# A packed first transfer, and a first group whose keys are folded apart from its values

**Trace summary.** One profiled execution on the slowest core, in us unless ns is written; L12 is line 12 of the kernel. 1 busy time (PEld: TensorE's weight loads), 2 busy tenths in 40 slices (PEclk: granted clock), 3 DMA queues, 4 the chain that ended last, 5 costly groups with the idle time before them and its releaser, 6 DMA issues. The chain is left out here.

```text
span 170.9 us, 3032 instructions; the slowest of 8 cores (167.5 to 170.9 us)
## 1 busy us (share of the span) xinstructions
PE 155.3 (91%) x1145; PEld 122.6 (72%) x1145; DVE 107.0 (63%) x209; ACT 80.2 (47%) x146; POOL 82.7 (48%) x97
## 2 busy tenths in 40 slices
PE   6489899999999969999988799979989999988993
PEld 2246697979797737779877479859977665556992
DVE  0023838666784786699897897566988774116841
ACT  3011614434252240252657779924986767153620
POOL 4002394868982399549989495043996000010000
PEclk9858999999999996999999999999999999999999
DMA  2999999999999208989500000000000000000001
GB/s 25 292 320 345 314 367 326 341 327 339 292 321 317 116 0 276 278 241 342 219 4 0 0 0 0 4 0 0 0 4 0 2 4 0 0 0 0 4 0 61
DMA packets 6897, 23.42 MB, mean 137 GB/s; under 512 B 995, under 2 KB 2147, under 8 KB 6244
## 3 DMA queue, kind: packets, MB, share of 16 engines
q1 hardware_dynamic: 6884, 23.24, 41.9%
HBM read 22.98 MB, written 0.26 MB: 136 GB/s over the span
## 5 line engine op out<-in xcount | busy, mean ns | idle before, releaser
L385 POOL TENSOR_TENSOR rowc<-rowc,bvw 128x256 f32<-128x256 f32 x32 | 24.5, 765 | 2.5
L459 PE MATMUL ps<-ring,ctxT 128*64 128x256 f32 x128 | 18.3, 431 | 2.9 <-DMA ring<-in_wgroups 2.9
L351 POOL TENSOR_TENSOR rstd<-vareps,mhalf 128x2 f32<-128x2 f32 x4 | 2.8, 701 | 34.4 <-DVE vareps L1223 22.1
L459 PEld LDWEIGHTS ps<-ring,ctxT 128*64 128x64 f32 x128 | 9.4, 152 | 9.6 <-issue 4.7
L459 PEld LDWEIGHTS ps<-kT,ring 128*128 128x128 f32 x128 | 14.9, 192 | 1.7 <-issue 1.7
L459 PE MATMUL ps<-kT,ring 128*128 128x65 f32 x128 | 15.3, 273 | 0.9 <-DVE WK_lo L1021 0.7
L379 POOL TENSOR_TENSOR bvw<-ring,consts 128x1024 f32<-128x1024 f32 x8 | 15.6, 1949 | 0.4
L359 POOL TENSOR_TENSOR w_lo<-ring,w_hi 128x2048 fp32r<-128x2048 f32 x3 | 14.3, 4758 | 0.8 <-ACT w_hi L902 0.6
L871 ACT ACTIVATE kv_raw<-ps 128x512 f32<-128x512 f32 x8 | 4.8, 595 | 20.2 <-PE ps L459 20.2
L1195 DVE TENSOR_REDUCE mx<-ps 128x2 f32<-128x640 f32 x16 | 13.0, 822 | 1.8 <-PE ps L459 1.4
L885 ACT ACTIVATE p_sb<-p_sb 128x520 f32<-128x520 f32 x8 | 5.1, 637 | 12.2 <-DVE p_sb L1042 12.2
(11 more groups left out here) (166 smaller groups left out, 430.4 us busy)
## 6 DMA issues: line engine op xcount, KB each, us to landing
ring<-in_wgroups SPq DMA_DIRECT2D x32, 512.0 KB, 15.1
ring<-in_wmlp SPq DMA_DIRECT2D x4, 1024.0 KB, 10.3
l1w<-in_l1w SPq DMA_DIRECT2D x1, 1024.0 KB, 13.2
rows_bc<-in_rows SPq DMA_DIRECT2D x4, 128.0 KB, 13.0
x_sb<-in_x SPq DMA_DIRECT2D x1, 256.0 KB, 8.5
out<-out_sb SPq DMA_DIRECT2D x2, 128.0 KB, 1.8
consts<-in_consts SPq DMA_DIRECT2D x1, 99.0 KB, 5.9
ctxT<-in_ctxT SPq DMA_DIRECT2D x1, 64.0 KB, 2.4
```

Of the source, the lines that this page charges most:

```text
L351: nc.gpsimd.tensor_tensor(rstd[:], vareps[:], mhalf[:].unsqueeze(1).broadcast_to([P, QT, 1]), ALU.pow).then_inc(sem("rstd_done"), 1)
L385: nc.gpsimd.tensor_tensor(rowc[:, g // NG], rowc[:, g // NG], bvw[:, h], ALU.add).then_inc(sem("rowc_done"), 1)
L459: return pe.matmul(o, w, r, start=start, stop=stop, **k)
```

**Old kernel.**

| what | before |
|---|---|
| time, median of 3 (lowest to highest) | 174.03 us (173.89 to 174.08) |
| time of the profiled execution | 172.96 us |
| its span, slowest of 8 cores (fastest) | 170.9 us (167.5 us) |
| TensorE busy | 155.3 us, 91% |
| VectorE, ScalarE, GpSimd busy | 107.0, 80.2, 82.7 us |
| TensorE's waits for ring weights, in total | 2.9 us |
| k, v, q or o weights of a group | 512 KB each, 32 transfers |
| x, constants, context | 256, 99, 64 KB |

**Reference program.**

```python
def _cross_attention(q_in, kv_in, wq, bq, wk, bk, wv, bv, wo, bo, bias_k, bias_v):
    kh = (kv_in @ wk + bk).reshape(b, t, H, K)
    vh = (kv_in @ wv + bv).reshape(b, t, H, K)
    kh = jnp.concatenate([kh, jnp.broadcast_to(bias_k, (b, 1, H, K))], axis=1)
    vh = jnp.concatenate([vh, jnp.broadcast_to(bias_v, (b, 1, H, K))], axis=1)
    logits = jnp.einsum('bqhk,bthk->bhqt', qh, kh) / scale
    ...
h = _layer_norm(x, ln1_scale, ln1_offset)
x = res + _cross_attention(h, xf_1, wq1, bq1, wk1, bk1, wv1, bv1, wo1, bo1, bias_k1, bias_v1)
```

**Modification.** The context, the constants and x are laid side by side on the host and come in one transfer, `early`, the first on SyncE's queue. The first keys' weights are issued by ScalarE. SyncE's next transfers are the first group's q, v and o, then the second group's four. On TensorE the residual goes first, then the keys of group 0 alone, the turn of the normalised rows, the turn of the keys (into a logit bank), the fold of the keys, the values of group 0, its logits, the turn of its values, and only then the second group.

```diff
-TURNS = [("kv", 0), ("h", 0), ("kv", 1), ...
+TURNS = [("h", 0), ("kv", 0), ("kv", 1), ...
...
-        x_sb = sb("x_sb", [P, QT, D])
-        ctxT = sb("ctxT", [P, DC, T])
+        early = sb("early", [P, DC * T + NCONST + QT * D])
+        ctxT = early[:, 0:DC * T].rearrange("p (c n) -> p c n", n=T)
+        consts = early[:, DC * T:DC * T + NCONST]
+        x_sb = early[:, DC * T + NCONST:].rearrange("p (t d) -> p t d", d=D)
...
-            sp.dma_start(ctxT[:], a["ctxT"].rearrange("(c p) n -> p c n", p=P)).then_inc(sem("ctx_in"), 16)
-            group_loads(0, "k")
-            sp.dma_start(consts[:], a["consts"]).then_inc(sem("const_in"), 16)
-            group_loads(0, "v")
-            sp.dma_start(x_sb[:], x_dram).then_inc(sem("x_in"), 16)
-            group_loads(1, "kv")
-            group_loads(0, "qo")
-            group_loads(1, "qo")
+            sp.dma_start(early[:], a["early"]).then_inc(sem("early_in"), 16)
+            group_loads(0, "qvo")
+            group_loads(1, KINDS)
...
-            def A(g):
+            def A(g, kinds="kv"):
...
-                ins.then_inc(sem("kv_mm"), 1)
+                ins.then_inc(sem("kv_mm" if kinds[-1] == "v" else "k_first_mm"), 1)
...
+            def turn_first_keys():
+                pe.wait_ge(sem("k_first_raw"), 1)
+                for i in range(PAIRS):
+                    ins = pe.transpose(ps[:, LOG, i * P:(i + 1) * P], kv_raw[:, 0, i * P:(i + 1) * P], ident[:])
+                ins.then_inc(sem("k_first_turned"), 1)
+
+            def turn_first_values():
+                pe.wait_ge(sem("kvraw_done"), 1)
+                turn_bank_free("kv", 0)
+                for i in range(PAIRS, 2 * PAIRS):
+                    ins = pe.transpose(ps[:, kv_bank(0), i * P:(i + 1) * P], kv_raw[:, 0, i * P:(i + 1) * P], ident[:])
+                ins.then_inc(sem("kvt_mm"), 1)
...
-            A(0)
             X()
-            Tkv(0); A(1); turn_norm(0)
+            A(0, "k")
+            turn_norm(0)
+            turn_first_keys()
...
-            Bk(0); Tkv(1); C(0); Bk(1); E(0)
+            Bk(0); A(0, "v"); E(0); turn_first_values(); A(1); C(0); Tkv(1); Bk(1)
...
+            act.dma_start(wring(0, "k"), a["wgroups"][0, KINDS.index("k")]).then_inc(sem("wk_in0"), 16)
             act.wait_ge(sem("pool_const"), 1)
             A_(warm_act[:], ones[:, 0:1], ACT.Exp)
-            act.wait_ge(sem("const_in"), 16)
-            kv_out(0); kv_out(1); turned_norm(0); bqk_high(0); wk_hi(0); vw_hi(0); bqk_high(1); wk_hi(1); exp(0)
+            act.wait_ge(sem("k_first_mm"), 1)
+            A_(kv_raw[:, 0, 0:GH * T], ps[:, KV, 0:GH * T], ACT.Copy).then_inc(sem("k_first_raw"), 1)
+            act.wait_ge(sem("early_in"), 16)
+            turned_norm(0); bqk_high(0); wk_hi(0)
+            act.wait_ge(sem("kv_mm"), 1)
+            A_(kv_raw[:, 0, GH * T:], ps[:, KV, GH * T:], ACT.Copy).then_inc(sem("kvraw_done"), 1)
+            exp(0); kv_out(1); vw_hi(0); bqk_high(1); wk_hi(1)
...
+            def first_turned(n, bank, turned, dst, bias, made):
+                dve.wait_ge(sem(turned), 1)
+                V.tensor_tensor(dst[:, heads_of(0), 0:T], ps[:, bank, ...] + bias).then_inc(sem(made), 1)
...
-            kv_turned(0); norm_halves(0); kv_turned(1); wk_lo(0); vw_lo(0); wk_lo(1); maxima(0); less_max(0); sums(0); weights(0)
+            first_turned(0, LOG, "k_first_turned", kT, const("bk"), "kT_done")
+            norm_halves(0); wk_lo(0); maxima(0)
+            first_turned(1, kv_bank(0), "kvt_mm", vT, bvd[:], "vT_done")
+            less_max(0); kv_turned(1); vw_lo(0); sums(0); weights(0); wk_lo(1)
```

More of the change, by code:

```diff
@@ L79 @@
 WARM_BANK = (KV, FREE)
-TURNS = [("kv", 0), ("h", 0), ("kv", 1), ("kv", 2), ("p", 0), ("kv", 3), ("p", 1), ("kv", 4), ("p", 2), ("p", 3), ("kv", 5),
+TURNS = [("h", 0), ("kv", 0), ("kv", 1), ("kv", 2), ("p", 0), ("kv", 3), ("p", 1), ("kv", 4), ("p", 2), ("p", 3), ("kv", 5),
          ("h", 1), ("kv", 6), ("p", 4), ("p", 5), ("p", 7), ("h", 2)]
@@ L127, in build_program @@
         mhalf = sb("mhalf", [P, 1])
-        consts = sb("consts", [P, NCONST])
         rows_bc = sb("rows_bc", [P, len(ROWS_BC), D])
@@ L272, in build_program @@
         W_HALF = (slice(0, DC * F), slice(DC * F, DC * F + FC * D))
-        x_dram = a["x"].rearrange("(t p) d -> p t d", p=P)
         out_dram = out.rearrange("(t p) d -> p t d", p=P)
@@ L343, in _ @@
                                     pattern=[[-1, P]], channel_multiplier=1).then_inc(sem("ident_done"), 1)
-            pool.wait_ge(sem("const_in"), 16)
-            nc.gpsimd.tensor_copy(kT[:, :, T], const("biask")).then_inc(sem("bias_cols"), 1)
             def root(n):
@@ L389, in _ @@
             root(0)
+            pool.wait_ge(sem("early_in"), 16)
+            nc.gpsimd.tensor_copy(kT[:, :, T], const("biask")).then_inc(sem("bias_cols"), 1)
             query_bias(0); query_bias(1)
@@ L467, in turn_bank_free @@
                     pe.wait_ge(sem(name), each * (n + 1))
-            def A(g):
+            def A(g, kinds="kv"):
                 wait(pe, "kvraw_done", g)
-                for n, kind in enumerate("kv"):
+                for kind in kinds:
+                    n = "kv".index(kind)
                     w_in(pe, g, kind)
@@ L557, in X @@
             def X():
-                pe.wait_ge(sem("x_in"), 16)
+                pe.wait_ge(sem("early_in"), 16)
                 for qt in range(QT):
@@ L588, in _ @@
             keep_warm(WARM_UP, LOG)
-            pe.wait_ge(sem("ctx_in"), 16)
+            pe.wait_ge(sem("early_in"), 16)
             pe.wait_ge(sem("ident_done"), 1)
             pe.wait_ge(sem("pool_const"), 1)
-            A(0)
             X()
-            Tkv(0); A(1); turn_norm(0)
-            pe.wait_ge(sem("const_in"), 16)
+            A(0, "k")
+            turn_norm(0)
+            turn_first_keys()
+            pe.wait_ge(sem("early_in"), 16)
             pe.wait_ge(sem("bias_cols"), 1)
-            Bk(0); Tkv(1); C(0); Bk(1); E(0)
+            Bk(0); A(0, "v"); E(0); turn_first_values(); A(1); C(0); Tkv(1); Bk(1)
             for g in range(2, NG + 1):
@@ L1017, in kv_turned @@
                                     bias[:, heads_of(g)].unsqueeze(2).broadcast_to([P, GH, T]), ALU.add).then_inc(sem(made), 1)
+            def first_turned(n, bank, turned, dst, bias, made):
+                dve.wait_ge(sem(turned), 1)
+                V.tensor_tensor(dst[:, heads_of(0), 0:T],
+                                ps[:, bank, n * GH * T:(n + 1) * GH * T].rearrange("p (h t) -> p h t", t=T),
+                                bias[:, heads_of(0)].unsqueeze(2).broadcast_to([P, GH, T]), ALU.add).then_inc(sem(made), 1)
             def wk_lo(g):
@@ L1089, in norm_halves @@
                                     ).then_inc(sem("hTl_done"), 1)
-            dve.wait_ge(sem("const_in"), 16)
-            V.tensor_tensor(bvd[:], const("bv"), const("biasv"), ALU.subtract).then_inc(sem("bvd_done"), 1)
-            dve.wait_ge(sem("x_in"), 16)
+            dve.wait_ge(sem("early_in"), 16)
             norm_stats(0)
             norm_rows(0)
+            dve.wait_ge(sem("early_in"), 16)
+            V.tensor_tensor(bvd[:], const("bv"), const("biasv"), ALU.subtract).then_inc(sem("bvd_done"), 1)
+            first_turned(0, LOG, "k_first_turned", kT, const("bk"), "kT_done")
+            norm_halves(0); wk_lo(0); maxima(0)
             dve.wait_ge(sem("bvd_done"), 1)
-            kv_turned(0); norm_halves(0); kv_turned(1); wk_lo(0); vw_lo(0); wk_lo(1); maxima(0); less_max(0); sums(0); weights(0)
+            first_turned(1, kv_bank(0), "kvt_mm", vT, bvd[:], "vT_done")
+            less_max(0); kv_turned(1); vw_lo(0); sums(0); weights(0); wk_lo(1)
             for g in range(2, NG):
@@ L1262 @@
         "bo": np.stack([v[f"{l0}bo{n + 1}"] for n in range(LAYERS)]).reshape(1, LAYERS, D),
-        "consts": np.concatenate([packed[name] for name in CONSTS], 1),
         "rows": np.stack([v[l0 + "b_fc2"], v[l1 + "mlp_b2"], v[l1 + "kv_b"][1::2], v[l1 + "out_b"]]),
@@ L1270 @@
     shared = {k: np.ascontiguousarray(x) for k, x in shared.items()}
-    in_maps = [{**shared, "x": np.ascontiguousarray(v["x"][b]), "ctxT": np.ascontiguousarray(v["ctx_2048"][b].T),
+    consts = np.concatenate([packed[name] for name in CONSTS], 1)
+    in_maps = [{**shared, "early": np.concatenate([rows_of(v["ctx_2048"][b].T), consts, rows_of(v["x"][b])], 1),
                 "mask": np.ascontiguousarray(v["mask_BxS2_ik0"][b:b + 1])} for b in range(B)]
```

**After the run.** Change in run time: +0.74%.

The changed kernel takes 175.29 us (median of 20 runs, 173.71 to 176.13) where the kernel before, on the same chip, takes 173.65 us. The ratio is 1.0074 with a 95% interval of 1.0053 to 1.0096: slower by about 1.3 us. The ratio is formed from the fast runs of both kernels alone, so it isn't the quotient of the two medians (1.009). The profiled execution took 175.89 us, 2.9 us more than that of the kernel before (172.96 us), so the slowest cores of the two profiles show the mechanism and not its usual size. Its spans run from 167.7 us (core 2) to 174.1 us (core 5).

The account below looks back on a forecast made before the run. The prediction took the first 25 us, where arrivals and the clock hold TensorE, as the bound. Its terms, 12.8 + 0.6 + 10.4 + 1.2, put the third group's projection at 25.0 us, 0.2 later: 174.2 us, range 173.2 to 175.2.

Parts of the forecast that it names:

- slower as the likeliest outcome: Whole kernel: chances given were slower 0.38, faster 0.32, within 0.2% 0.30.
- strongest way to a slower end: First group: the sparser start keeps the clock low through the first fold and the values, ending at 175.1 us.
- the sum: Time to the third group's projection: 12.8 + 0.6 + 10.4 + 1.2 = 25.0 us, 0.2 later than before.
- The packed landing at about 7.6 us: First arrival: the packed 419 KB lands at about 7.6 us, with the keys' 512 KB flowing beside it, landing at 8.
- All still at the low clock: 12.8 us: TensorE's start: residual (2.08 us), keys (1.77) and six transposes (about 1.5) run at the low clock, until 12.8 us.
- About 1 us more: First fold and values: the cost if the clock stays low through them, giving 175.1 us.
- The earlier x buys what the exposed chain gives back: Up to the third group's projection: no wait for normalised rows, but new exposed waits; net 0.2 us later.
- What counts is when the third group's projection starts: First 25 us: only this start matters, 24.75 us before, since TensorE is busy 37.06 of 37.25 us behind it.

**Why the prediction was right, and where it was short.**

The prediction said 174.2 us, a loss of 0.2 us, in a range of 173.2 to 175.2 us, with slower as the likeliest outcome. The loss was 1.3 us. That is 174.9 us from the 173.65 us of the kernel before, just inside the range; the plain median of 175.29 us lies 0.1 us above it. The prediction's strongest way to a slower end was a clock that stays low through the first fold and the values, for 1 us more and 175.1 us in all. That this figure came so close is partly luck: in the profiled execution one core of eight did so, and in the mean of the cores the loss came from a later start and from a wait that the sum had left out.

The main cause is the keys' transfer issued beside the packed one. The packed transfer holds everything that TensorE's first products need, and 512 KB of the keys' weights, needed behind them, share the DMA engines with it: it lands 7.0 us after its issue (mean of the cores), and alone on its queue with the keys behind it after 3.9 us. With that one issue moved back, and all else of the change kept, the kernel goes from a ratio of 1.0074 to one of 0.9856. In the mean of the cores the first work then starts 2.3 us earlier (5.61 us, not 7.88) and the way to the third group's projection (group 2, counted from 0) is 1.1 us shorter. So the packing and the new order are worth 1.4% together; the parallel issue takes that away and 0.7% more.

- **"The packed landing at about 7.6 us."** Nearly right: the residual starts at 7.88 us in the mean, 6.66 to 9.55 us by core. But it was read as harmless beside the 7.29 us of before. The mean start before is 6.77 us, so the first work comes 1.1 us later. This step failed: the sum compared with the slowest core, for the start and for the 24.75 us of the third group's projection, which is 24.37 us in the mean.
- **"All still at the low clock: 12.8 us", and the rest at the full one.** As a sum it slipped by 0.15 us (7.6, 2.08, 1.77 and 1.5 make 12.95). From the first work to the third group's projection it gave 17.4 us (7.6 to 25.0); the mean of the cores is 17.0 us, and the four that start at the low clock's pace and speed up by the fold need 16.8 to 17.7 us. So it held for most cores. On the core that ended last it failed: the prediction had the full clock back by the first fold, since in the trace before it was back at 14.45 us. On that core the granted clock is 0.50 until 20 us and 0.69 in the two microseconds behind: the keys' fold takes 3.65 us, not the 1.97 us of full clock, and the third group's projection starts at 28.69 us where 25.0 us was said. With 18 warming products instead of 10 the same kernel keeps its clock, starts no earlier, needs 15.4 us in place of 17.0 us from the first work to that projection, and takes 2.6 us less.
- **"About 1 us more" for the slower way.** The mechanism is real: the slowest core needs 20.3 us from the first work to the third group's projection, where cores at full clock need 15.6 us, and the changed kernel gains 2.6 us when 18 warming products (of no use but to keep TensorE busy) in place of 10 keep its clock up. But it is not all loss by the change, since the kernel before gains 1.2 us from the same edit, and in the mean of the cores the clock costs both about as much: 17.0 against 15.4 us in the changed kernel, 17.6 against 16.3 us in the kernel before, where two cores still fell to the low clock and the later start may have shortened waits for data too.
- **"The earlier x buys what the exposed chain gives back."** Too modest. With 18 warming products the new order needs 15.4 us from the first work to the third group's projection, and the old one 16.0 us on the six cores that keep their clock: a gain of 0.6 us, as large as that of the two kernels without the edit (17.0 against 17.6).
- **"What counts is when the third group's projection starts."** Not all: the sum left out that the first pass of the loop, from that projection to the next group's, would change. It takes 9.4 us, not 8.9 us, on every core. The second group's keys come so late that GpSimd starts the row constant of group 0 behind them and holds the third group's query bias; with the row constant moved ahead of the second group's query bias, six of eight cores are back at 8.9 to 9.0 us, though the kernel's time doesn't show the gain.
- **Mean of the cores, as a sum.** First work 1.1 us later, way to the third group's projection 0.6 us shorter (17.6 to 17.0), first pass 0.5 us longer: 1.0 us at the fourth group's projection (33.27 to 34.30), of the 1.3 us measured.

What stays open is how the loss divides between the late start and the lower clock, which the warming alone can't part, since it also moves the start of the kernel before. The time is that of the slowest core, and the runs show how much hangs on one. In 12 of the 20 runs of the changed kernel, at 175.25 to 176.13 us, the core that ends last spans 173.4 to 174.3 us; its mean granted clock is 0.961 in seven of them, as on the slowest core of the profile, and 1.00 in five, which no profile shows. The other eight runs take 173.71 to 174.72 us. In 17 runs of the kernel before no core's mean clock is below 0.970 and none spans more than 172.3 us.

**What to carry to other kernels.**

Give the first transfer that the work waits for the DMA engines to itself: here 512 KB on a second queue made it land after 7.0 us in place of 3.9 us. When a start is moved, price it by the engine's clock as well: here starting 2.3 us earlier, on a clock that then stayed up, was worth 3.8 us. Read the start and the clock on every core, and not on the slowest alone. When work is delayed in one list, look at what stands behind it in the other engines' lists, here a constant that had run in a pause that the change closed.

**What the runs showed of the hardware that was not expected.**

Two transfers issued together on two queues, 419 KB and 512 KB, landed 0.2 us apart (means of 7.0 and 7.2 us after issue). With the 512 KB behind the 419 KB on one queue, the first landed after 3.9 us, and the second was in use at 6.75 to 8.04 us, against landing at 7.9 us in the mean when they shared, so sharing delayed the one and didn't speed the other. The Trainium skill, in "DMA: Bandwidth & Descriptors" under "Issuing engines are not separate DMA queues", says that transfers started by different engines run on the same 16 DMA engines and interleave, and that starting them on several at once saves only the time to issue them. By that rule the parallel issue could win no more than the 0.4 us that an issue takes here; the traces agree that the two interleave, landing 0.2 us apart, and show that it cost the first transfer 3.1 us (7.0 against 3.9).

The clock can stay low for long in spite of work. On the slowest core of the changed kernel the granted clock read 0.50 from 8 to 20 us, though TensorE was busy for 1.58 to 2.00 us of every 2 us in that time.

The granted clock doesn't always show a slow engine. Timeline and window of core 4 of the changed kernel:

```profile
6.79 2.04 PE L453 MATMUL ps<-early,ident 128*128 128x256 f32 x4 [1.02 <-DMA early<-in_early]
8.77 1.76 PE L453 MATMUL ps<-ring,early 128*64 128x256 f32 x8
```

```profile
6.79:10.50 3.71, 3.71 (x13) 1.95 (x13) 1.86 (x8) 0.00 (x0) 0.90 (x2) 1.00 1.00 304
```

The window says 1.00, and the four products take 2.04 us, as long as on core 5 at 0.50 (2.05 us), where core 2 needs 1.10 us. The starts say the same: the next products begin 1.98 us behind these, and on core 2 1.03 us (6.66 to 7.69). So read the clock beside the durations. The Trainium skill, in "TensorE: Matmul & The Clock Gate" under "Seeing it yourself", warns that the trace's events of the clock have been unreliable on trn2; this trace, with 1.00 beside 2.04 us, fits that.
